# Pairwise field products: samples laid out by field on the host, and all loads in the store queue

## The chip, the cores and the metric

The kernel runs on one core of one Trainium2 chip. The metric is device time in microseconds (us) of one execution; lower is better. All times below come from runs of the kernel before and from one profiled execution of it.

## What is computed

For each of 2048 samples there is a matrix x of 32 rows (d) by 64 columns (h). For each row d the kernel forms the products of all pairs of columns i < j; there are 64 x 63 / 2 = 2016 such pairs.

```python
x = inputs.reshape(-1, F, D)                      # (2048, 32, 64)
xt = jnp.transpose(x, (0, 2, 1))
had = jnp.einsum('bhd,bmd->bhmd', xt, xt)         # 64 x 64 x 32 for each sample
had = had.reshape(B, F, D, D)                     # F = 32, D = 64
iu, ju = jnp.triu_indices(D, k=1)
return had[:, :, iu, ju].reshape(B, -1)           # 32 x 2016 for each sample
```

The reshape of `had` regroups the indices: field f of the output holds the pairs that columns 2f and 2f+1 (even and odd) form with all columns, over the 32 values of d. The input is 16.8 MB, the output 528.5 MB, both float32.

## The kernel before

The 2048 samples make 16 tiles of 128, one sample to a partition. A tile's output is cut into **units** of 8 fields, four to a tile; the first tile has six smaller and full ones (2, 2, 4, 8, 8, 8 fields). Two product buffers in SBUF take turns, so unit c may be computed when the store of unit c - 2 has landed.

Four engines work side by side, each with an instruction list of its own, and semaphores hold the order:

- ScalarE issues the loads of x into `x_row` (two slots, a tile's load as soon as the slot has been read), then `expand` makes three copies for each tile: line 103 puts the sample into field order (`even_odd`, in SBUF, 2048 elements per partition), lines 104 and 105 write the even half of each field twice in a row into `even_twice` (in PSUM, 992 and 1024 elements). Before it expands tile t, it waits until VectorE and GpSimd have finished tile t - 2.
- VectorE multiplies the rows with i < 32 (line 128, 17 instructions for each unit, about 1520 of the 2016 products of a field) from `even_twice` and `even_odd`; it waits for all three copies of a tile.
- GpSimd multiplies the other rows (line 155, 17 instructions) from `even_odd` alone; it waits for the first copy.
- SyncE waits for both halves of a unit and issues its store (line 176), a DMA of 8064 KB for a full unit. It issues nothing else. Its last wait (line 187) is for the last stores to land.

Loads go through ScalarE's DMA queue (q10 in the profile), stores through SyncE's (q1). Both are served by the same sixteen DMA engines.

Of the kernel before, what the change touches and what calls it, by code (L numbers as in the profile page):

```python
# [5 lines left out]
F32 = mybir.dt.float32  # L6
MULT = mybir.AluOpType.mult

P = 128
SLOTS = 2  # L10
BUFFERS = 2
GROUP = 8
PAD = 32
FIRST_GROUPS = (2, 2, 4, 8, 8, 8)


def interleaved(*runs):
# [17 lines left out]


def build(nc: bass.Bass, x_dram: bass.AP, out_dram: bass.AP):
    batch, D, H = x_dram.shape
    F = H // 2
    ROWS = H - 1  # L40
    row_starts = [i * (H - 1) - i * (i - 1) // 2 for i in range(ROWS + 1)]
    PAIRS = row_starts[-1]
    TILES = batch // P
    W = H - 1
    assert F == D and out_dram.shape[1] == F * PAIRS

# [11 lines left out]
    def first_unit(t):  # L58
        return 0 if t == 0 else FIRST_UNITS + (t - 1) * UNITS

    x_tiles = x_dram.rearrange("(t p) d h -> t p (d h)", p=P)
    out_tiles = out_dram.rearrange("(t p) n -> t p n", p=P)
    COPIES = 3

    with ExitStack() as ctx:  # L65
        x_rows = [ctx.enter_context(nc.sbuf_tensor(f"x_row{s}", [P, D * H], F32)) for s in range(SLOTS)]

        even_odd = [ctx.enter_context(nc.sbuf_tensor(f"even_odd{s}", [P, F * H + PAD], F32))
                    for s in range(SLOTS)]

        even_twice = ctx.enter_context(nc.psum_tensor("even_twice", [P, SLOTS, F * W + PAD], F32))
        products = [ctx.enter_context(nc.sbuf_tensor(f"products{b}", [P, GROUP * PAIRS], F32))
                    for b in range(BUFFERS)]

        sbuf_pads_set = ctx.enter_context(nc.semaphore("sbuf_pads_set"))
        psum_pads_set = ctx.enter_context(nc.semaphore("psum_pads_set"))
        x_loaded = [ctx.enter_context(nc.semaphore(f"x_loaded{s}")) for s in range(SLOTS)]
        tile_expanded = ctx.enter_context(nc.semaphore("tile_expanded"))
        upper_computed = ctx.enter_context(nc.semaphore("upper_computed"))
        lower_computed = ctx.enter_context(nc.semaphore("lower_computed"))  # L80
        unit_stored = [ctx.enter_context(nc.semaphore(f"unit_stored{b}")) for b in range(BUFFERS)]
        block = ctx.enter_context(nc.Block())

        def place(buffer, k, i, m):
            pitch = products[buffer].shape[1]
            return bass.AP(products[buffer], row_starts[i], [[pitch, P], [PAIRS, k], [ROWS - i, m], [1, ROWS - i]])

        def row_operand(slot, k, i, m):
            pitch = even_odd[slot].shape[1]
            return bass.AP(even_odd[slot], (i % D) * H + i + 1,  # L90
                           [[pitch, P], [0, k], [H + 1, m], [1, ROWS - i]])

        @block.scalar
        def _(act):
            def load(t, slot):
                act.dma_start(x_rows[slot][:, :], x_tiles[t]).then_inc(x_loaded[slot], 16)

            def expand(slot):
                by_field = x_rows[slot][:, :].rearrange("p (d f two) -> p f two d", d=D, two=2)
                even = by_field[:, :, 0, :]  # L100
                both = even_odd[slot][:, 0:F * H].rearrange("p (f two d) -> p f two d", two=2, d=D)
                twice = even_twice[:, slot, 0:F * W].rearrange("p (f w) -> p f w", w=W)
                nc.scalar.copy(both, by_field).then_inc(tile_expanded, 1)  # L103
                nc.scalar.copy(twice[:, :, 0:D - 1], even[:, :, 1:D]).then_inc(tile_expanded, 1)  # L104
                nc.scalar.copy(twice[:, :, D - 1:W], even).then_inc(tile_expanded, 1)  # L105

            for t in range(SLOTS):
                load(t, t)

            act.wait_ge(psum_pads_set, SLOTS)  # L110
            for t in range(TILES):
                slot = t % SLOTS
                act.wait_ge(x_loaded[slot], 16 * (t // SLOTS + 1))  # L113
                if t >= SLOTS:
                    act.wait_ge(upper_computed, len(upper) * first_unit(t - SLOTS + 1))
                    act.wait_ge(lower_computed, len(lower) * first_unit(t - SLOTS + 1))
                expand(slot)
                if t + SLOTS < TILES:
                    act.wait_ge(tile_expanded, COPIES * (t + 1))
                    load(t + SLOTS, slot)  # L120

        @block.vector
        def _(dve):
            def multiply(slot, fields, buffer, i, m):
                k = fields[1] - fields[0]
                first = bass.AP(even_twice, slot * (F * W + PAD) + fields[0] * W + i,
                                [[SLOTS * (F * W + PAD), P], [W, k], [1, m], [1, ROWS - i]])
                return nc.vector.tensor_tensor(place(buffer, k, i, m), first, row_operand(slot, k, i, m), MULT)  # L128

            for s in range(SLOTS):  # L130
                nc.vector.memset(even_twice[:, s, F * W:F * W + PAD], 0.0).then_inc(psum_pads_set, 1)  # L131
            dve.wait_ge(psum_pads_set, SLOTS)
            dve.wait_ge(sbuf_pads_set, SLOTS)
            for t in range(TILES):
                for n, fields in enumerate(first_plan if t == 0 else plan):
                    c = first_unit(t) + n
                    if n == 0:
                        dve.wait_ge(tile_expanded, COPIES * (t + 1))  # L138
                    if c >= BUFFERS:
                        dve.wait_ge(unit_stored[c % BUFFERS], 16 * (c // BUFFERS))  # L140
                    for i, m, follows in upper:
                        if follows is not None:
                            dve.wait_ge(upper_computed, len(upper) * c + follows + 1)
                        multiply(t % SLOTS, fields, c % BUFFERS, i, m).then_inc(upper_computed, 1)

        @block.gpsimd
        def _(pool):
            def multiply(slot, fields, buffer, i, m):
                k, r = fields[1] - fields[0], i - D
                pitch = even_odd[slot].shape[1]  # L150
                first = bass.AP(even_odd[slot], fields[0] * H + D + r + 1,
                                [[pitch, P], [H, k], [1, m], [1, ROWS - i]])
                second = bass.AP(even_odd[slot], r * H + D + r + 1,
                                 [[pitch, P], [0, k], [H + 1, m], [1, ROWS - i]])
                return nc.gpsimd.tensor_tensor(place(buffer, k, i, m), first, second, MULT)  # L155

            for s in range(SLOTS):
                nc.gpsimd.memset(even_odd[s][:, F * H:F * H + PAD], 0.0).then_inc(sbuf_pads_set, 1)  # L158
            pool.wait_ge(sbuf_pads_set, SLOTS)
            for t in range(TILES):  # L160
                for n, fields in enumerate(first_plan if t == 0 else plan):
                    c = first_unit(t) + n
                    if n == 0:
                        pool.wait_ge(tile_expanded, COPIES * t + 1)
                    if c >= BUFFERS:
                        pool.wait_ge(unit_stored[c % BUFFERS], 16 * (c // BUFFERS))
                    for i, m, follows in lower:
                        if follows is not None:
                            pool.wait_ge(lower_computed, len(lower) * c + follows + 1)
                        multiply(t % SLOTS, fields, c % BUFFERS, i, m).then_inc(lower_computed, 1)  # L170

        @block.sync
        def _(sp):
            def store(t, fields, buffer):
                f0, f1 = fields
                sp.dma_start(out_tiles[t][:, f0 * PAIRS:f1 * PAIRS],
                             products[buffer][:, 0:(f1 - f0) * PAIRS]).then_inc(unit_stored[buffer], 16)

            for t in range(TILES):
                for n, fields in enumerate(first_plan if t == 0 else plan):  # L180
                    c = first_unit(t) + n
                    sp.wait_ge(upper_computed, len(upper) * (c + 1))
                    sp.wait_ge(lower_computed, len(lower) * (c + 1))
                    store(t, fields, c % BUFFERS)
            total = first_unit(TILES)
            for b in range(BUFFERS):
                sp.wait_ge(unit_stored[b], 16 * (total // BUFFERS))


# [14 lines left out]
```

## Time and profile before

| | us |
|---|---|
| median of 3 runs | 1296.21 (1295.87 to 1296.43) |
| the profiled execution | 1295.79 |
| its span, first to last instruction | 1294.0 |
| VectorE busy | 897.2 |
| GpSimd busy | 733.2 |
| ScalarE busy | 117.5 |

The profile has a page, which sums the whole execution, and views that can be asked for a stretch or a line. The chain of work that ended last starts at the last instruction and follows back what released each step; its rows are put in order of time. A window gives the busy time of engines and the DMA share between two moments, counted from the start of the span. The DMA share is the mean busy share of the sixteen DMA engines; as a packet is counted at its start, a short window can show a little over or under the truth. A wait for several semaphores is put down to the one that came last.

### The profile page before, as it was taken

How to read it: one execution, taken by the hardware profiler on the slowest of the kernel's cores; microseconds unless marked ns; L12 is line 12 of the kernel's file. 1: busy time of each engine (PE TensorE's matmuls, PEld its weight loads, DVE VectorE, ACT ScalarE, POOL GpSimd, SP SyncE). 2: the span in 40 equal slices, each digit the busy share in tenths (PEclk: the TensorE clock that was granted, in tenths of full speed). 3: DMA queues.
4: the chain of work that ended last, by engine and by line, in shares of the span. 5: the costliest groups of instructions: out<-in, count | busy, mean ns of one | idle time of the engine just before them, and what ended most of it. 6: DMA issues, size and time to landing. Idle time of an engine off the chain costs nothing.

```text
span 1294.0 us, 2523 instructions
## 1 busy us (share of the span) xinstructions
DVE 897.2 (69%) x1124; ACT 117.5 (9%) x49; POOL 733.2 (57%) x1128
## 2 busy tenths in 40 slices
DVE  4866867767668667676676666766767767767762
ACT  4020020200102010020100202002020020200000
POOL 4764745746646556555565565654655656655751
DMA  6899999999999999999999999999999999999998
GB/s 248 361 419 443 415 444 419 449 413 447 436 423 427 435 445 415 443 408 452 417 417 427 433 416 421 435 425 414 443 421 415 447 437 425 441 421 441 421 441 363
DMA packets 11828, 545.43 MB, mean 422 GB/s; under 512 B 1312, under 2 KB 1312, under 8 KB 1312
## 3 DMA queue, kind: packets, MB, share of 16 engines
q1 hardware_dynamic: 9504, 528.49, 95.0%
q10 hardware_dynamic: 2304, 16.78, 3.3%
q14 instruction: 20, 0.16, 0.0%
HBM read 16.78 MB, written 528.48 MB: 421 GB/s over the span
## 4 chain that ended last, share of the span: by engine, by line
DMA 62%; DVE 35%; ACT 1%; issue 0%; DVEq 0%; ACTq 0%
DMA out_dram<-products 62%; DVE products L128 35%; DMA x_row<-x_dram 0%; ACT even_odd L103 0%; ACT even_twice L105 0%; ACT even_twice L104 0%; ACT L103 0%; DVEq L65 0%; DVEq L138 0%; ACTq L113 0%
## 5 line engine op out<-in xcount | busy, mean ns | idle before, releaser
L128 DVE TENSOR_TENSOR products<-even_twice,even_odd 128x704 f32<-128x704 f32 (+19 forms) x1122 | 897.1, 879 | 371.5 <-DMA out_dram<-products 358.0
L155 POOL TENSOR_TENSOR products<-even_odd 128x112 f32<-128x112 f32 (+18 forms) x1122 | 732.8, 697 | 533.3 <-DMA out_dram<-products 523.3
L103 ACT COPY even_odd<-x_row 128x2048 f32<-128x2048 f32 x16 | 58.6, 3663 | 1000.7 <-DVE products L128 1000.3
L105 ACT COPY even_twice<-x_row 128x1024 f32<-128x1024 f32 x16 | 31.0, 1938 | 0.0
L104 ACT COPY even_twice<-x_row 128x992 f32<-128x992 f32 x16 | 29.1, 1822 | 0.0
L103 ACT ACT_TABLE_LOAD x1 | 1.3, 1283 | 5.8 <-DMA x_row<-x_dram 5.8
L131 DVE MEMSET even_twice<- 128x32 f32 x2 | 0.1, 85 | 0.8 <-PEq L197 0.8
L158 POOL MEMSET even_odd<- 128x32 f32 x2 | 0.2, 124 | 0.3 <-POOLq L197 0.3
L197 POOL MEMSET const-float32-0.0<- 128x1 f32 x1 | 0.1, 98 | 0.2 <-issue 0.2
L197 POOL MEMSET const-bfloat16-1.0<- 128x1 bf16 x1 | 0.1, 101 | 0.0
L197 POOL MEMSET const-uint8-127<- 128x1 uint8 x1 | 0.1, 101 | 0.0
L197 POOL MEMSET const-float32-1.0<- 128x1 f32 x1 | 0.1, 98 | 0.0
## 6 DMA issues: line engine op xcount, KB each, us to landing
out_dram<-products SPq DMA_DIRECT2D x63, 8064.0 KB, 24.7
x_row<-x_dram ACTq DMA_DIRECT2D x16, 1024.0 KB, 25.9
out_dram<-products SPq DMA_DIRECT2D x2, 2016.0 KB, 9.5
out_dram<-products SPq DMA_DIRECT2D x1, 4032.0 KB, 11.0
```

What stands on the lines that cost most here:

```text
L103: nc.scalar.copy(both, by_field).then_inc(tile_expanded, 1)
L104: nc.scalar.copy(twice[:, :, 0:D - 1], even[:, :, 1:D]).then_inc(tile_expanded, 1)
L105: nc.scalar.copy(twice[:, :, D - 1:W], even).then_inc(tile_expanded, 1)
L128: return nc.vector.tensor_tensor(place(buffer, k, i, m), first, row_operand(slot, k, i, m), MULT)
L131: nc.vector.memset(even_twice[:, s, F * W:F * W + PAD], 0.0).then_inc(psum_pads_set, 1)
L155: return nc.gpsimd.tensor_tensor(place(buffer, k, i, m), first, second, MULT)
L158: nc.gpsimd.memset(even_odd[s][:, F * H:F * H + PAD], 0.0).then_inc(sbuf_pads_set, 1)
L197: nc = bacc.Bacc("TRN2", target_bir_lowering=False, num_devices=1)
```

## The change

On the host each sample is laid out by field before the launch: for each field first the 32 even, then the 32 odd values, the order that `even_odd` had. The loads therefore go straight into `even_odd`, which becomes one SBUF tensor with ten slots; `x_row` and the copy of line 103 are gone. GpSimd waits for the load itself, and ScalarE keeps only the two doubling copies, whose source now has unit stride. An 8-element copy at ScalarE's start (`warm`) comes ahead of its first wait for data.

All loads are issued by SyncE, in the queue of the stores: tiles 0 to 4 before the first unit's store, 5 to 8 before the second's, 9 before the third's. In tile t > 0, the load of tile t + 9 stands after the store of the tile's first unit, behind a wait for all of tile t - 1. The first tile has five units (2, 6, 8, 8, 8 fields).

```diff
-SLOTS = 2
+SLOTS = 10
 BUFFERS = 2
+DOUBLED = 2
-PAD = 32
-FIRST_GROUPS = (2, 2, 4, 8, 8, 8)
+PAD = 8
+DOUBLED_PAD = 32
+FIRST_GROUPS = (2, 6, 8, 8, 8)
+FIRST_LOADS = ((0, 1, 2, 3, 4), (5, 6, 7, 8), (9,))
...
-        x_rows = [... f"x_row{s}", [P, D * H] ...]
-        even_odd = [... f"even_odd{s}", [P, F * H + PAD] ...]
+        even_odd = ctx.enter_context(nc.sbuf_tensor("even_odd", [P, SLOTS, STRIDE], F32))
+        warm = ctx.enter_context(nc.sbuf_tensor("warm", [P, PAD], F32))
...
         @block.scalar
         def _(act):
-            def load(t, slot): ...
-            def expand(slot): ...
+            def double(t):
+                fields = even_odd[:, t % SLOTS, 0:F * H].rearrange("p (f two d) -> p f two d", two=2, d=D)
+                even = fields[:, :, 0, :]
+                twice = even_twice[:, t % DOUBLED, 0:F * W].rearrange("p (f w) -> p f w", w=W)
+                nc.scalar.copy(twice[:, :, 0:D - 1], even[:, :, 1:D]).then_inc(even_doubled, 1)
+                nc.scalar.copy(twice[:, :, D - 1:W], even).then_inc(even_doubled, 1)
+            act.wait_ge(sbuf_pads_set, 1)
+            nc.scalar.copy(warm[:, :], even_odd[:, 0, F * H:F * H + PAD]).then_inc(act_warm, 1)
+            act.wait_ge(psum_pads_set, DOUBLED)
             for t in range(TILES):
+                act.wait_ge(x_loaded[t % SLOTS], 16 * (t // SLOTS + 1))
+                if t >= DOUBLED:
+                    act.wait_ge(upper_computed, len(upper) * first_unit(t - DOUBLED + 1))
+                double(t)
...
         @block.vector
-                        dve.wait_ge(tile_expanded, COPIES * (t + 1))
+                        dve.wait_ge(even_doubled, 2 * (t + 1))
...
         @block.gpsimd
-                        pool.wait_ge(tile_expanded, COPIES * t + 1)
+                        pool.wait_ge(x_loaded[t % SLOTS], 16 * (t // SLOTS + 1))
...
         @block.sync
         def _(sp):
+            def load(t):
+                sp.dma_start(even_odd[:, t % SLOTS, 0:F * H], x_tiles[t]).then_inc(x_loaded[t % SLOTS], 16)
...
                     c = first_unit(t) + n
+                    for u in FIRST_LOADS[c] if c < len(FIRST_LOADS) else ():
+                        load(u)
+                    u = t - 1 + SLOTS
+                    if t > 0 and n == 1 and u < TILES:
+                        sp.wait_ge(upper_computed, len(upper) * first_unit(t))
+                        sp.wait_ge(lower_computed, len(lower) * first_unit(t))
+                        load(u)
                     sp.wait_ge(upper_computed, len(upper) * (c + 1))
                     sp.wait_ge(lower_computed, len(lower) * (c + 1))
                     store(t, fields, c % BUFFERS)
...
-    x = np.ascontiguousarray(r_inputs)
+    x = np.asarray(r_inputs).reshape(batch, fields, dim // 2, 2)
+    x = np.ascontiguousarray(x.transpose(0, 2, 3, 1))
```

## Rows read from the trace of the kernel before

**Rows 1.** The page: busy time with its share; DMA queues, megabytes, share.

```profile
DVE 897.2 (69%) x1124; ACT 117.5 (9%) x49; POOL 733.2 (57%) x1128
...
q1 hardware_dynamic: 9504, 528.49, 95.0%
q10 hardware_dynamic: 2304, 16.78, 3.3%
```

**Rows 2.** Chain that ended last: start us, length us, what.

```profile
0.74 4.96 DMA x_row<-x_dram
...
5.78 1.28 ACT L103
...
7.07 3.66 ACT even_odd L103
...
14.42 8.70 DVE products L128 x34
...
35.05 13.99 DVE products L128 x17
...
69.54 13.99 DVE products L128 x17
...
1039.96 24.71 DMA out_dram<-products
```

**Rows 3.** Windows at the front: stretch, length, engines' busy us, PEclk, DMA share, GB/s.

```profile
0.00:1.50 1.50, 0.12 (x2) 0.00 (x0) 0.39 (x6) 1.00 0.00 0
1.50:7.50 6.00, 0.00 (x0) 1.71 (x2) 0.00 (x0) 1.00 0.87 350
7.50:14.50 7.00, 0.08 (x1) 6.78 (x3) 3.62 (x13) 1.00 0.00 0
1.50:50.00 48.50, 31.23 (x69) 15.87 (x7) 31.04 (x73) 1.00 0.69 276
36.00:50.00 14.00, 14.00 (x18) 0.00 (x0) 14.00 (x22) 1.00 0.67 286
```

**Rows 4.** Timeline at the front: start us, length us, engine, instruction.

```profile
10.64 1.83 ACT L104 COPY even_twice<-x_row 128x992 f32<-128x992 f32 x1
10.88 9.26 POOL L155 TENSOR_TENSOR products<-even_odd 128x124 f32<-128x124 f32 x34 [9.96 <-ACT even_odd L103]
12.41 1.88 ACT L105 COPY even_twice<-x_row 128x1024 f32<-128x1024 f32 x1
```

**Rows 5.** Windows with and without loads, columns as in the windows above.

```profile
110.01:1025.95 915.94, 643.22 (x782) 79.87 (x33) 523.25 (x782) 1.00 1.00 428
1025.95:1255.54 229.59, 167.79 (x204) 14.53 (x6) 136.54 (x204) 1.00 1.00 432
...
652.00:672.00 20.00, 12.44 (x16) 0.00 (x0) 9.79 (x16) 1.00 0.99 410
...
1064.69:1140.68 75.99, 55.93 (x69) 7.26 (x3) 45.51 (x68) 1.00 1.01 435
```

**Rows 6.** DMA view of 110.01:1025.95 (twice), 1025.95:1255.54, 0:8: queues; issues, us to landing.

```profile
q10 hardware_dynamic: 1616, 11.67, 3.1%
...
out_dram<-products SPq DMA_DIRECT2D x46, 8064.0 KB, 25.4
...
out_dram<-products SPq DMA_DIRECT2D x12, 8064.0 KB, 24.0
...
x_row<-x_dram ACTq DMA_DIRECT2D x2, 1024.0 KB, 6.0
```

**Rows 7.** Who waited for whom: us in total, times, longest.

```profile
ACT even_odd L103 <- DVE products L128: 1000.3, 14, 73.6
...
SPq L183 <- POOL products L155: 1075.2, 66, 19.9
SPq L187 <- DMA out_dram<-products: 23.6, 1, 23.6
```

**Rows 8.** Line 176's instructions: ns min/median/max, first and last start us.

```profile
L176 SPq DMA_DIRECT2D out_dram<-products x66: 332/332/375, 18.8 to 1269.6; - x66
```

More of the change, by code:

```diff
@@ L37, in build @@
 def build(nc: bass.Bass, x_dram: bass.AP, out_dram: bass.AP):
-    batch, D, H = x_dram.shape
-    F = H // 2
+    batch, F, two, D = x_dram.shape
+    H = two * D
     ROWS = H - 1
@@ L43, in build @@
     TILES = batch // P
+    STRIDE = F * H + PAD
+    DOUBLED_STRIDE = F * (H - 1) + DOUBLED_PAD
     W = H - 1
@@ L59, in first_unit @@
         return 0 if t == 0 else FIRST_UNITS + (t - 1) * UNITS
-    x_tiles = x_dram.rearrange("(t p) d h -> t p (d h)", p=P)
+    x_tiles = x_dram.rearrange("(t p) f two d -> t p (f two d)", p=P)
     out_tiles = out_dram.rearrange("(t p) n -> t p n", p=P)
-    COPIES = 3
     with ExitStack() as ctx:
[L66 to L71, printed above, removed]
+        even_odd = ctx.enter_context(nc.sbuf_tensor("even_odd", [P, SLOTS, STRIDE], F32))
+        even_twice = ctx.enter_context(nc.psum_tensor("even_twice", [P, DOUBLED, DOUBLED_STRIDE], F32))
+        warm = ctx.enter_context(nc.sbuf_tensor("warm", [P, PAD], F32))
         products = [ctx.enter_context(nc.sbuf_tensor(f"products{b}", [P, GROUP * PAIRS], F32))
@@ L77, in build @@
         x_loaded = [ctx.enter_context(nc.semaphore(f"x_loaded{s}")) for s in range(SLOTS)]
-        tile_expanded = ctx.enter_context(nc.semaphore("tile_expanded"))
+        act_warm = ctx.enter_context(nc.semaphore("act_warm"))
+        even_doubled = ctx.enter_context(nc.semaphore("even_doubled"))
         upper_computed = ctx.enter_context(nc.semaphore("upper_computed"))
@@ L86, in place @@
             return bass.AP(products[buffer], row_starts[i], [[pitch, P], [PAIRS, k], [ROWS - i, m], [1, ROWS - i]])
[L88 to L91, printed above, removed]
         @block.scalar
         def _(act):
[L95 to L110, printed above, removed]
-            for t in range(TILES):
[L112 to L120, printed above, removed]
@@ L122, in _ @@
+            nc.scalar.copy(warm[:, :], even_odd[:, 0, F * H:F * H + PAD]).then_inc(act_warm, 1)
+            act.wait_ge(psum_pads_set, DOUBLED)
+            for t in range(TILES):
+                act.wait_ge(x_loaded[t % SLOTS], 16 * (t // SLOTS + 1))
+                if t >= DOUBLED:
+                    act.wait_ge(upper_computed, len(upper) * first_unit(t - DOUBLED + 1))
+                double(t)
         @block.vector
         def _(dve):
[L124 to L133, printed above, removed]
+            def multiply(t, fields, buffer, i, m):
+                k, slot = fields[1] - fields[0], t % SLOTS
+                first = bass.AP(even_twice, (t % DOUBLED) * DOUBLED_STRIDE + fields[0] * W + i,
+                                [[DOUBLED * DOUBLED_STRIDE, P], [W, k], [1, m], [1, ROWS - i]])
+                second = bass.AP(even_odd, slot * STRIDE + i * H + i + 1,
+                                 [[SLOTS * STRIDE, P], [0, k], [H + 1, m], [1, ROWS - i]])
+                return nc.vector.tensor_tensor(place(buffer, k, i, m), first, second, MULT)
@@ L134, in _ @@
+            for s in range(DOUBLED):
+                nc.vector.memset(even_twice[:, s, F * W:F * W + DOUBLED_PAD], 0.0).then_inc(psum_pads_set, 1)
+            dve.wait_ge(psum_pads_set, DOUBLED)
             for t in range(TILES):
@@ L143, in _, with multiply @@
                             dve.wait_ge(upper_computed, len(upper) * c + follows + 1)
-                        multiply(t % SLOTS, fields, c % BUFFERS, i, m).then_inc(upper_computed, 1)
+                        multiply(t, fields, c % BUFFERS, i, m).then_inc(upper_computed, 1)
         @block.gpsimd
         def _(pool):
[L148 to L154, printed above, removed]
+            def multiply(t, fields, buffer, i, m):
+                k, r, at = fields[1] - fields[0], i - D, (t % SLOTS) * STRIDE + D
+                first = bass.AP(even_odd, at + fields[0] * H + r + 1,
+                                [[SLOTS * STRIDE, P], [H, k], [1, m], [1, ROWS - i]])
+                second = bass.AP(even_odd, at + r * H + r + 1,
+                                 [[SLOTS * STRIDE, P], [0, k], [H + 1, m], [1, ROWS - i]])
                 return nc.gpsimd.tensor_tensor(place(buffer, k, i, m), first, second, MULT)
-            for s in range(SLOTS):
-                nc.gpsimd.memset(even_odd[s][:, F * H:F * H + PAD], 0.0).then_inc(sbuf_pads_set, 1)
-            pool.wait_ge(sbuf_pads_set, SLOTS)
+            nc.gpsimd.memset(even_odd[:, :, F * H:STRIDE], 0.0).then_inc(sbuf_pads_set, 1)
+            pool.wait_ge(sbuf_pads_set, 1)
             for t in range(TILES):
@@ L169, in _ @@
                             pool.wait_ge(lower_computed, len(lower) * c + follows + 1)
-                        multiply(t % SLOTS, fields, c % BUFFERS, i, m).then_inc(lower_computed, 1)
+                        multiply(t, fields, c % BUFFERS, i, m).then_inc(lower_computed, 1)
         @block.sync
         def _(sp):
+            def load(t):
+                sp.dma_start(even_odd[:, t % SLOTS, 0:F * H], x_tiles[t]).then_inc(x_loaded[t % SLOTS], 16)
             def store(t, fields, buffer):
@@ L186, in _ @@
             for b in range(BUFFERS):
-                sp.wait_ge(unit_stored[b], 16 * (total // BUFFERS))
+                sp.wait_ge(unit_stored[b], 16 * len(range(b, total, BUFFERS)))
 def kernel(r_inputs):
@@ L193 @@
     from concourse.bass_utils import run_bass_kernel_spmd
-    x = np.ascontiguousarray(r_inputs)
-    batch, fields, dim = x.shape
+    batch, fields, dim = r_inputs.shape
+    x = np.asarray(r_inputs).reshape(batch, fields, dim // 2, 2)
+    x = np.ascontiguousarray(x.transpose(0, 2, 3, 1))
     nc = bacc.Bacc("TRN2", target_bir_lowering=False, num_devices=1)
```

## The prediction

> **What bounds the kernel now.** I read the page first, then the chain that ended last, then the windows and the DMA view of single stretches. On the page the DMA engines are the only resource near full: stores take 95.0% of the sixteen engines' span and loads 3.3%, while VectorE is busy 69% of it [rows 1]. The chain says the same in time: in the steady part it alternates 13.99 us of VectorE (one unit of 8 fields) with about 25 us of waiting for a store to land, as from 1039.96 us [rows 2]. That wait is long because the other buffer's store is ahead in the queue, so compute is not what is short. A time is therefore made of three things: when the DMA engines start, how many bytes pass at what rate, and how long the engines stand without work.
>
> They stand without work at the front. From 1.5 to 50 us their share is 0.69 [rows 3], so 0.31 x 48.5 = 15.0 us are lost, most of it in two holes. From 7.5 to 14.5 us the share is 0.00: tiles 0 and 1 are loaded, but no store can exist before ScalarE has loaded its table (1.28), rearranged tile 0 (3.66) and doubled it (1.83 and 1.88), and VectorE has computed [rows 2, 4]. From 36 to 50 us it is 0.67 [rows 3]: VectorE computes the first full unit, 35.05 to 49.04 us [rows 2], while only the 4-field store is left to move.
>
> The rate has two values. From 1025.95 to 1255.54 us no load runs; twelve unit stores take 229.59 us, 19.13 us each, at 432 GB/s and a DMA share of 1.00 [rows 5, 6]. From 110.01 to 1025.95 us, with 46 unit stores, the share is 1.00 too but the rate 428 GB/s [rows 5, 6]; 46 x 19.13 = 880.0 us of the 915.94 are stores, and the other 35.9 us carry 11.67 MB of loads [rows 6], 11.1 loads: **3.2 us for a load that is mixed with stores**. At the start two loads alone pass within a window of 6.0 us at a share of 0.87 [rows 3]: 5.2 us of transfer, **2.6 us for a load by itself**.
>
> Check on the kernel before: store 3 lands at 69.5 us [rows 2]; 62 unit stores and 12 loads follow, 62 x 19.13 + 12 x 3.2 = 1224.5, which gives 1294.0, the span.
>
> **The change part by part.**
>
> Removed: 16 copies of 3.66 us (rows to field layout) and the x_row tiles. In the steady part ScalarE waited 1000.3 us for VectorE ahead of them [rows 7], so there they were free. On the path one stood, at the front, with the table load: 1.28 + 3.66 = 4.94 us [rows 2].
>
> Moved, the table load: the new 8-element copy pulls it to about 1 us, under the 4.96 us in which tile 0 is fetched [rows 2]; without that cover it would cost 1.28 us once. The doubling copies now read unit stride instead of a stride of two; no row shows such a read, so I bound a copy from 0 to 1.88 us and take the 1.83 and 1.88 of the old ones [rows 4], since these have the same count of elements and the same target.
>
> Moved, the loads: all go from ScalarE's queue to SyncE's, into which the stores go too. Issuing a store there takes 0.33 us [rows 8], so 16 loads some 5.3 us of SyncE, which waits 1075.2 us for GpSimd [rows 7]: free. The added wait ahead of a later load is for all units of tile t-1; SyncE has waited for the same counts before it stored that tile's last unit, so it passes at once. The store of the tile's second unit, VectorE and GpSimd behind it, lose the 0.33 us only, beneath the store in flight.
>
> **The new front**, all from rows. The first packets move at about 1.8 us (share 0.00 before 1.5 us, then 5.2 of 6 us [rows 3]). Loads 0 to 4 keep the engines busy to 1.8 + 5 x 2.6 = 14.8. Tile 0 lands at 5.7 as before [rows 2], if the queue works in order: two loads issued together land in a median of 6.0 us, the first after 4.96, so the second after about 7.0 [rows 2, 6], one behind the other. Doubling to 9.5; a 2-field unit on VectorE is 8.70 / 2 = 4.35 [rows 2], to 13.9; about 1.1 us from issue to first packet, as for the load (0.74 to 1.8): 15.0. Gap 0.2 us. GpSimd starts at 5.8 and needs 9.26 / 2 = 4.6 [rows 4]: earlier. Store 0 (2 of 8 fields, 4.8 us) and loads 5 to 8 (10.4) fill the engines to 30.2. The 6-field unit lies two thirds of the way from 4.35 (two fields) to 13.99 (eight), 10.8: its store comes at 24.7, cover 4.4 us after the 1.1. It and load 9 (14.3 + 2.6) last to 47.1; unit 2 is done at 38.7, cover 7.3. Unit 3 waits for store 1 (landed about 45), done at 59.0, first packet 60.1 against 66.2, cover 6. From then on the cover is 19.13 - 13.99 - 1.1 - 0.2 for landing (store 3: 49.04 + 1.1 + 19.13 = 69.3, landed 69.5), some 3.8 us, as now, and 2.6 more in tiles with a load. GpSimd does the same units with less busy time than VectorE, 733.2 us against 897.2 [rows 1], so it stays second. Both holes close.
>
> **The sum.** Start 1.8. Ten early loads that run in blocks, 10 x 2.6 = 26. Six later loads, each one block between two stores of the same queue: no row shows that order; the bounds are 2.6 (alone) and 3.2 (mixed packet by packet), and I take 2.9, the middle, since one load among stores of one queue is neither. 17.4. Stores: 16 tiles x 4 = 64 unit stores x 19.13 = 1224.3. Gap 0.2. Landing of the last store and the end, as now (the last store is issued at 1269.6 us [rows 8] and the wait for it, 23.6 us [rows 7], ends near 1293.5, of 1294.0): 0.2 + 0.5 = 0.7. Span 1270.4, against 1294.0. The profiled execution took 1295.79 beside its span of 1294.0, 1.8 more, and the median of the runs is 0.4 above that: 1270.4 + 1.8 = 1272.2 for the execution, 1272.6 for the median. I forecast **1272.6 us**, 1.8% faster.
>
> Its own range: below, a store at 75.99 / 4 = 19.0 us, as in the quickest tile [rows 5], takes 64 x 0.13 = 8.3 off, and loads that ran at the stores' 432 GB/s, 1.05 MB in 2.43 us, would take 16 x 0.17 = 2.7 more, since nothing excludes less than 2.6 with a start-up in it: 1261.6. Above, 3.2 for the six loads adds 1.8, and the copies and the gap at the front up to 1: 1275.4.
>
> The Trainium skill, "DMA: Bandwidth & Descriptors", section Issuing engines are not separate DMA queues, speaks against a part of this gain: DMAs from several issuing engines run on the same sixteen and interleave, and the choice of queue saves only issue time. By it the choice of queue would leave the price of a load at 3.2, which is rival A. The lower rate with loads agrees that they interleave [rows 5]; no run here shows loads in the stores' queue.
>
> **The rivals.**
> A. *Only the holes close.* Every load, the early ones too, costs 3.2, because loads and stores of different engines still overlap and the loss is not one of the queue's order. 1.8 + 16 x 3.2 + 1224.3 + 0.2 + 0.7 = 1278.2, time 1280.4. For it: from 652 to 672 us, with a load, the rate is 410 GB/s at a share of 0.99 [rows 5], so the loss is in the packets, not in gaps. Against it: the first five loads have no store to meet.
> B. *Slower.* One queue that holds both directions must empty the engine at each change from loading to storing. The new order has 17 such changes (five loads, store, four, store, one, then six single loads). The dearest price from rows is a whole isolated trip, 4.96 - 2.6 = 2.4 us [rows 2]: 17 x 2.4 = 40.8, span 1311.2, time 1313. It decides from (1294.0 - 1270.4) / 17 = 1.4 us a change. Against it: now each load puts 8 packets per engine (128 rows over sixteen) among store packets, so up to 16 changes, and costs 0.6 us more than alone, 0.04 a change; the share stays 1.00 [rows 5].
> C. *The five first loads don't land in order* but share the engines: tile 0 lands at 14.8, doubling to 18.5, store 0 at 24.0 and a hole of 9 us returns: span 1279.4, time 1282. Against it the two landings above. That the queue takes fewer DMAs than it is given (the change then doing less than it says) costs nothing: even with two at a time, load 4 is issued at about 10 us, before store 0.
>
> **How the numbers follow.** Forecast 0.80, A 0.10, C 0.05, B 0.05. A measurement of this kernel tells 0.2%, 2.6 us, from no change. Forecast, A and C are all faster; of B, 0.03 is slower, 0.01 within 0.2%, and 0.01 a price so small that it is still faster: faster 0.96, same 0.01, slower 0.03. The range must take in the forecast's 1261.6 to 1275.4 and A's 1280.4: 1262 to 1281.
>
> **What would show it.** Right: the first VectorE product near 9.5 us and the first store near 14; the DMA share from 2 to 50 us at 0.97 or more; VectorE's unit still 13.99; span 1260 to 1274. A would show as a full front and a rate of some 410 to 420 GB/s round each load; B as a share under 1.00 behind each load; C as a first product near 18 us. I am wrong if a unit store without loads doesn't take 19.1 us again, or if a hole opens behind the 6-field unit.

## The result, and the profile after

The changed kernel takes 1274.76 us (median of 4 runs, 1273.91 to 1275.78) against 1296.32 us beside it: a ratio of 0.9835, with a 95% interval of 0.9817 to 0.9852. The forecast was 1272.6 us in a range of 1262 to 1281. The profiled execution took 1275.04 us, its span is 1273.2 against 1294.0, so 20.8 us of span went.

The page of the changed kernel: busy time, DMA share in 40 slices, and queues.

```profile
DVE 895.7 (70%) x1107; ACT 32.4 (3%) x34; POOL 730.6 (57%) x1110
...
DMA  9999999999999999999999999999999999999998
...
q1 hardware_dynamic: 11664, 545.26, 99.6%
...
L99 ACT COPY even_twice<-even_odd 128x992 f32<-128x992 f32 x16 | 15.8, 989 | 1064.4 <-DVE products L121 1060.4
L100 ACT COPY even_twice<-even_odd 128x1024 f32<-128x1024 f32 x16 | 16.1, 1009 | 0.0
```

VectorE and GpSimd do what they did [rows 1]; one DMA queue now carries everything, and the first of the 40 slices is full. A doubling copy takes 0.99 and 1.01 us; it was 1.83 and 1.88 [rows 4].

The front of the changed kernel in its timeline (start, length, engine, instruction; in brackets the idle time ahead and its releaser):

```profile
0.73 1.28 ACT L104 ACT_TABLE_LOAD   x1 [0.73 <-PEq L201]
...
0.74 2.56 SPq L165 DMA_DIRECT2D even_odd<-x_dram  x5
...
5.75 0.99 ACT L99 COPY even_twice<-even_odd 128x992 f32<-128x992 f32 x1 [3.53 <-DMA even_odd<-x_dram]
...
7.79 28.96 DVE L121 TENSOR_TENSOR products<-even_twice,even_odd 128x252 f32<-128x252 f32 x51 [6.85 <-ACT even_twice L100]
...
12.20 0.35 SPq L169 DMA_DIRECT2D out_dram<-products  x1
...
22.89 0.34 SPq L169 DMA_DIRECT2D out_dram<-products  x1
...
45.53 13.98 DVE L121 TENSOR_TENSOR products<-even_twice,even_odd 128x1008 f32<-128x1008 f32 x17 [8.78 <-DMA out_dram<-products]
```

The table load lies under the first load, tile 0 lands at 5.7 us although five loads are queued, and the first product comes at 7.79 us instead of 14.42 [rows 2]. VectorE runs 51 instructions, three units, without a pause, and then waits for the DMA engines as in the steady part.

Store 2, the first full unit's, lands at 66.99 us by the chain:

```profile
36.78 30.21 DMA out_dram<-products
```

Windows of the changed kernel (columns as in rows 3). The first is the front, the second two unit stores without a load, the third 24 unit stores with six loads, the last 34 unit stores without.

```profile
1.50:50.00 48.50, 33.43 (x56) 4.58 (x6) 29.44 (x56) 1.00 1.03 428
67.02:105.04 38.02, 27.95 (x34) 1.93 (x2) 22.74 (x34) 1.00 1.00 434
105.04:583.88 478.84, 335.48 (x408) 11.60 (x12) 272.97 (x408) 1.00 1.00 429
583.88:1234.69 650.81, 475.26 (x578) 13.53 (x14) 386.69 (x578) 1.00 1.00 432
```

From 1.5 to 50 us the DMA share is 1.03 (packets count at their start), where it was 0.69 [rows 3]. A unit store without loads takes 650.81 / 34 = 19.14 us, as it did [rows 5]. The third window gives 478.84 - 24 x 19.14 = 19.5 us for six loads, 3.2 us each, what a load cost when it was mixed with the stores.

### The profile page after: what moved, and what is told of

Read it like the earlier page. It is cut to its first block, busy times and chain, and to the rows that moved or that the text cites. A ratio compares the mean times of both kernels' runs of the same rounds, so it can differ in the third digit from the quotient of the medians.

```text
span 1273.2 us, 2477 instructions
## 1 busy us (share of the span) xinstructions
DVE 895.7 (70%) x1107; ACT 32.4 (3%) x34; POOL 730.6 (57%) x1110
## 4 chain that ended last, share of the span: by engine, by line
DMA 61%; DVE 36%; ACT 0%; issue 0%; DVEq 0%; ACTq 0%
DMA out_dram<-products 61%; DVE products L121 36%; DMA even_odd<-x_dram 0%; ACT even_twice L99 0%; ACT even_twice L100 0%; DVEq L70 0%; DVEq L130 0%; ACTq L108 0%
## 5 line engine op out<-in xcount | busy, mean ns | idle before, releaser
L121 DVE TENSOR_TENSOR products<-even_twice,even_odd 128x976 f32<-128x976 f32 (+18 forms) x1105 | 895.6, 887 | 352.1 <-DMA out_dram<-products 345.3
L146 POOL TENSOR_TENSOR products<-even_odd 128x112 f32<-128x112 f32 (+17 forms) x1105 | 730.2, 704 | 515.1 <-DMA out_dram<-products 510.2
L99 ACT COPY even_twice<-even_odd 128x992 f32<-128x992 f32 x16 | 15.8, 989 | 1064.4 <-DVE products L121 1060.4
L100 ACT COPY even_twice<-even_odd 128x1024 f32<-128x1024 f32 x16 | 16.1, 1009 | 0.0
## 6 DMA issues: line engine op xcount, KB each, us to landing
even_odd<-x_dram SPq DMA_DIRECT2D x16, 1024.0 KB, 14.8
```

The lines of the kernel that those rows point to most:

```text
L100: nc.scalar.copy(twice[:, :, D - 1:W], even).then_inc(even_doubled, 1)
```

## The experiments

Each kernel below is the changed kernel with an edit, timed beside the kernel before. The theory: the gain is the DMA engines' idle time at the front, filled by loads that are there early. Its rivals: the shorter path to the first product, and the queue the loads stand in.

### Two slots in place of ten

```diff
-SLOTS = 10
+SLOTS = 2
-FIRST_LOADS = ((0, 1, 2, 3, 4), (5, 6, 7, 8), (9,))
+FIRST_LOADS = ((0, 1),)
```

> The changed kernel with two operand slots in place of ten: loads 0 and 1 ahead of the first store, every later load one tile ahead, still in the store queue; layout, table load and front path of the changed kernel stay. If the gain is the filling of the DMA engines at the front (theory), two holes return: from 7.0 us (two loads done) to 13.3 (first store's first packet), 6.3 us, and from 18.1 to 24.0 behind the first store, 5.9 us; with eight more loads single at some 3.2 us instead of 2.7, 4 us more: span 1273.2 + 16 = 1289 us, between 1284 and 1291. If the gain is the shorter path to the first product (rival), which stays, the span is 1273 to 1277 us.

Measured: 1291.9 us, span 1290.0, ratio to the kernel before 0.9967 (0.9954 to 0.9979). Its windows behind the two first loads, behind the first store, and of the whole front:

```profile
7.00:13.00 6.00, 5.39 (x19) 2.44 (x3) 6.00 (x18) 1.00 0.15 62
18.00:23.50 5.50, 5.50 (x10) 0.00 (x0) 5.50 (x10) 1.00 0.00 0
1.50:50.00 48.50, 39.54 (x63) 4.58 (x6) 35.50 (x66) 1.00 0.80 339
```

Both holes are where they were computed, with VectorE and GpSimd busy in them. Host layout, short front path and store queue together are worth 4.3 us (1296.2 to 1291.9); the ten slots are worth the other 17.1 (to 1274.76). Not all of that is holes: the share of the front fell from 1.03 to 0.80, which is 11 us of 48.5. The rest goes with the loads, of which eight more now stand single: the packets of all sixteen took 49.5 us an engine in this run's trace and 44.0 in the changed kernel's, 5.5 us more. The path to the first product as the main cause has fallen.

### All loads in ScalarE's queue

```diff
         @block.scalar
+            for u in range(5):
+                load(u)
...
                 double(t)
+                if t == 1:
+                    for u in range(5, SLOTS):
+                        load(u)
+                if t >= 2 and t - 2 + SLOTS < TILES:
+                    act.wait_ge(lower_computed, len(lower) * first_unit(t - 1))
+                    load(t - 2 + SLOTS)
...
```

SyncE's loads, and its wait ahead of the late ones, are gone. The places are near those of the changed kernel but not the same: loads 5 to 9 are issued together once tile 1 is doubled, and load 10 lands at 111 us, not 127.

> The changed kernel with all its loads, ten slots ahead at the same moments, issued by ScalarE in its own queue. Theory: the front stays full and a late load costs about the same mixed (3.2 us) as it did in the store queue in the changed kernel (3.2 us by the chain), so the span is 1272 to 1275 us. Rival, the store queue is what saves: the six late loads and the five that now meet the first stores cost up to 0.6 us more each and the stores wait between their packets, span 1278 us or more.

Measured: 1273.8 us (1271.39 to 1274.43), span 1272.3, ratio 0.9823 (0.9808 to 0.9838): not to be told from the changed kernel. Its front is as full (share 1.02 in the first row), and its unit store without loads is 19.07 us (572.05 / 30 in the second):

```profile
1.50:50.00 48.50, 34.87 (x58) 5.35 (x6) 30.79 (x58) 1.00 1.02 420
...
661.69:1233.74 572.05, 419.35 (x510) 11.60 (x12) 341.12 (x510) 1.00 1.00 433
```

So where single loads are concerned, the queue is not what saves.

### A later first product

Tile 0's doubling copies are made four times over, so that VectorE starts later.

```diff
-                double(t)
+                for r in range(4 if t == 0 else 1):
+                    if r:
+                        act.wait_ge(even_doubled, 2 * r)
+                    double(t)
...
-                        dve.wait_ge(even_doubled, 2 * (t + 1))
+                        dve.wait_ge(even_doubled, 2 * (t + 4))
```

> The changed kernel with the two doubling copies of tile 0 made four times, one set after the other, so that the first product comes some 6.2 us later (three more sets of 2.0 us and a semaphore each). Theory: the first store's packets came at about 13.3 us while loads 0 to 4 keep the engines busy to 14.9, so 1.6 us of the delay are hidden and 4.6 show: span 1277.8 us, and all later stores are covered by the loads behind the first. Rival, the front path is the limit: the whole 6.2 shows, 1279.4 us. Rival, the queued loads hide any such delay: 1273 us.

Measured: 1279.26 us (spans of the four runs 1277.0 to 1278.9, the longest of them profiled), ratio 0.9871 (0.9856 to 0.9886); 4.5 us above the changed kernel. VectorE's first product comes at 13.65 us, 5.86 later:

```profile
13.65 28.97 DVE L124 TENSOR_TENSOR products<-even_twice,even_odd 128x252 f32<-128x252 f32 x51 [12.71 <-ACT even_twice L100]
```

and its window from 13 to 20 us has a share of 0.43, so 4.0 us of hole, with none later:

```profile
13.00:20.00 7.00, 6.35 (x20) 2.41 (x3) 6.42 (x14) 1.00 0.43 179
```

Of the delay 5.86 - 4.5 = 1.4 us are hidden (1.9 by the window), near the 1.6 computed, and the rest shows. By the times alone the theory (1277.8) and the first rival (1279.4) can't be told apart, since both lie near the runs; the hole of 4.0 us, less than the delay of 5.9, is what speaks for the theory. The first five loads cover the front with little to spare: 1.6 us.

### The first tile's units of before

```diff
-FIRST_GROUPS = (2, 6, 8, 8, 8)
+FIRST_GROUPS = (2, 2, 4, 8, 8, 8)
```

> The changed kernel with the first tile's units of before (2, 2, 4, 8, 8, 8 fields in place of 2, 6, 8, 8, 8), loads in the same places of the store queue. Theory: unit 3 (8 fields) waits for the second store, which lands at about 35.9 us behind loads 5 to 8, and takes 14 us of VectorE, so its first packet comes at 51 us, while the third store (4 fields) ends at 47: a hole of 4 us, span 1277 us. Rival, ten queued loads are cover enough whatever the units: 1273 us.

Measured: 1278.1 us, ratio 0.986 (0.9845 to 0.9874), 3.3 us above the changed kernel. The chain and a window show the hole: VectorE computes the first full unit until 49.94 us, and from 45 to 52 us the share is 0.53, 3.3 us lost. The queued loads don't replace the 6-field unit, whose store is what covers the full unit behind it.

```profile
16.49 19.44 DMA out_dram<-products
...
35.95 13.99 DVE products L121 x17
```

```profile
45.00:52.00 7.00, 7.00 (x11) 0.00 (x0) 6.37 (x11) 1.00 0.53 226
```

### What a late load costs

These runs go after the 3.2 us that a single load costs in the store queue too. For each store, the trace records when each of the sixteen DMA engines counts its part as landed; the time from the first to the last of them I call the spread. In the changed kernel it grew from 0.96 us (67 us) over 1.62 (184 us) to 3.95 (504 us) and stayed near that.

The first run leaves out the loads of tiles 10 to 15.

```diff
-                    u = t - 1 + SLOTS
-                    if t > 0 and n == 1 and u < TILES:
-                        sp.wait_ge(upper_computed, len(upper) * first_unit(t))
-                        sp.wait_ge(lower_computed, len(lower) * first_unit(t))
-                        load(u)
...
-                act.wait_ge(x_loaded[t % SLOTS], 16 * (t // SLOTS + 1))
+                act.wait_ge(x_loaded[t % SLOTS], 16)
...
```

GpSimd's wait for its operand changes in the same way.

> The changed kernel without the loads of tiles 10 to 15: these tiles are computed again from the operands of tiles 0 to 5, everything else stays. In the changed kernel the time between the first and the last landing of a store's sixteen engines grew from 1 to 4 us while the six late loads passed, and a unit store went from 19.01 to 19.14 us. Theory, the late loads drive the engines apart: the spread stays under 1.5 us, a unit store stays at 19.0 us to the end, and the span is 1273.2 - 6 x 3.2 - 45 x 0.13 = 1248 us. Rival, the engines drift apart by themselves and the loads cost only their bytes, 2.43 to 2.6 us each: spread and 19.14 return, span 1258 us.

Measured: 1255.78 us, ratio 0.9689 (0.9675 to 0.9702), span 1254.0. Six loads cost 1274.76 - 1255.78 = 19.0 us, 3.16 each. But the theory's other half fell: the spread grows without any load, from 0.80 us (105 us) over 2.52 (392 us) and 3.72 (583 us) to 3.96 (680 us), and a unit store takes 19.14 us in the first window already (497.56 / 26) and 613.13 / 32 = 19.16 in the second. So the span came between the theory's 1248 us and the rival's 1258: the theory had the price right, the rival the spread.

```profile
104.82:602.38 497.56, 363.50 (x442) 11.60 (x12) 296.05 (x442) 1.00 1.00 433
602.38:1215.51 613.13, 447.37 (x544) 13.53 (x14) 364.31 (x544) 1.00 1.00 431
```

The second run keeps all loads and puts the six late ones in one block.

```diff
-                    u = t - 1 + SLOTS
-                    if t > 0 and n == 1 and u < TILES:
+                    if t == SLOTS - 1 and n == 1:
                         sp.wait_ge(upper_computed, len(upper) * first_unit(t))
                         sp.wait_ge(lower_computed, len(lower) * first_unit(t))
-                        load(u)
+                        for u in range(SLOTS, TILES):
+                            load(u)
```

> The changed kernel with the loads of tiles 10 to 15 in one block behind the first store of tile 9, in place of one in each of the tiles 1 to 6. Theory, a single load between stores costs 3.2 us and drives the engines apart, a load in a block costs 2.7 as the first ten did: 6 x 0.5 = 3 us less, and 28 unit stores ahead of the block keep 19.01 in place of 19.14, 2 us less (there the changed kernel already paid): span 1268 us. Rival, the price and the spread come with the number of loads and not with their places: 1273 us.

Measured: **1271.01 us** (1270.64 to 1271.51), ratio 0.9806 (0.9792 to 0.9819), span 1269.7: faster than both kernels. A load costs (1271.01 - 1255.78) / 6 = 2.54 us. The window of the two unit stores that the block stands between shows the same: 53.69 - 2 x 19.14 = 15.4 us, 2.57 a load. Of the theory's gain the part that a block saves came, 0.6 us a load; the 2 us from quicker stores ahead of it did not, as these took 19.14 us too.

```profile
718.06:771.75 53.69, 27.96 (x35) 1.94 (x2) 22.78 (x34) 1.00 1.01 424
```

The third run is the same block in ScalarE's queue (the kernel with all loads there, and the loads of tiles 10 to 15 issued together at the start of tile 7).

> The kernel with all loads in ScalarE's own queue (ten slots) with the loads of tiles 10 to 15 issued in one block at the start of tile 7. Each load's packets then alternate with the stores' for a longer stretch. Theory, mixing by packet costs 2.9 to 3.2 us a load and a block in the other queue saves nothing: span 1272 us, as with single loads in that queue. Rival, any block of loads costs 2.7 each: 1269 us.

Measured: 1273.93 us, ratio 0.9828 (0.9815 to 0.9842): (1273.93 - 1255.78) / 6 = 3.0 us a load. In a block the queue matters: alternating with the stores' packets (the six take from 544 to 678 us) a load keeps the price of mixing. This block also came some 190 us earlier than the one in the store queue, and no run has the two in the same place.

The block of six was also later than the single loads. The fourth run moves the single loads later and leaves them single.

```diff
-                    u = t - 1 + SLOTS
-                    if t > 0 and n == 1 and u < TILES:
+                    u = t + 6
+                    if t > 3 and n == 1 and u < TILES:
```

> The changed kernel with the six single loads of tiles 10 to 15 moved three tiles later (one in each of the tiles 4 to 9 in place of 1 to 6), still one between two stores. The block of six was both later and a block. Theory, it is the block that saves, since a single load meets engines that stand up to 4 us apart and some of them read while the others write: 1275 to 1276 us, as the changed kernel or a little above. Rival, it is the later place that saves: 1271 to 1272 us.

Measured: 1275.64 us (1275.42 to 1276.22), ratio 0.9843 (0.983 to 0.9857). It is the block that saves, not the place.

The last two, on one chip, ask whether load 9, single at the front, is dear too, and whether the gain of the block was one of chips. The first adds this edit to the block of six; the second is the changed kernel as it is.

```diff
-FIRST_LOADS = ((0, 1, 2, 3, 4), (5, 6, 7, 8), (9,))
+FIRST_LOADS = ((0, 1, 2, 3, 4), (5, 6, 7, 8, 9))
```

> The kernel with the six late loads in one block, and load 9 moved up behind load 8, so that no load stands single: blocks of five, five and six. Theory, a single load costs 0.6 us more than one in a block: 1271.0 - 0.6 = 1270.4 us, and no hole at the front, since the first store then has 2.6 us more behind it. Rival, only loads that run beside full stores late in the kernel are dear: 1271.0 us.

> The changed kernel itself, unaltered, beside the three blocks on the same chip. Theory: 1274.8 us again, some 4 us above the three blocks. Rival, the gain of the block of six was a difference between chips or calls: within 1 us of the three blocks.

Measured: three blocks 1271.09 us (1271.07 to 1271.31), the changed kernel again 1275.13 (1274.04 to 1276.11). The 4 us of the late block stand; the 0.6 us expected of load 9 did not show, so where it is it costs nothing extra that could be seen.

Where the price of a late single load lies can be read from its packets (8 KB each), set beside the spread of its own sixteen landings:

```
                     landed at us   spread us   mean packet us
changed, load 9            48.0        0.97        0.310
changed, load 10          126.6        0.89        0.314
changed, load 11          206.3        1.95        0.329
changed, load 12          285.9        2.94        0.340
changed, load 13          366.1        3.70        0.397
changed, load 14          446.0        3.24        0.460
changed, load 15          525.9        3.38        0.420
block of six      739.7 to 752.7   3.07 to 3.74    0.324
```

While the engines land within 1 us of each other, a single load's packet takes 0.31 us. When the spread is near 3 us, longer than the 2.5 us of a load, a packet takes 0.34 to 0.46 us; in the later singles (tiles 4 to 9) it took 0.36 to 0.46. In the block the spread is as large, but only the last load, the one ahead of the next store, has slow packets (0.390 us); the five before it have 0.309 to 0.315. So the price goes with the spread and with a store right behind the load. The spread is not all of it: loads 4 and 8, the last of the two blocks at the front, took 0.342 and 0.361 us at spreads of 0.86 and 0.68.

What slows the packets stays open. That some engines read while others write, as the run with later singles supposed, isn't enough: in ScalarE's queue the five late single loads took 0.309 us a packet, each beside two to four storing engines on average, and the second to fifth load of the block there 0.309 to 0.310 beside eleven to twelve. In the run with the block there the price lies in the stores' packets instead: from 545 to 680 us they took 2.453 us on average, against a median of 2.380; over that stretch this is 3.5 us more an engine, about what the six loads cost above their bytes.

## Why the prediction was right, point by point

- **The bound.** Right: the DMA share is 1.00 in the windows of the steady part shown, VectorE's unit is 13.98 to 13.99 us as before [rows 2], a unit store without loads 19.14 against the 19.13 assumed.
- **The holes.** Right, and the main part of the gain: 15.0 us lost at the front became none. The run with two slots puts two holes back, the second of them earlier than in the kernel before (18 to 23.5 us, behind the first store). I laid the first hole of the kernel before, 7.5 to 14.5 us, to a store that came too late; what the two slots showed is that a shorter path alone still leaves a hole there, so it was the lack of loads as much.
- **The front's working.** Tile 0 landed at 5.7 us in order, as assumed, so rival C fell. The doubling copies were bounded by 0 and 1.88 us and taken at the old 1.83 and 1.88; with unit stride they take 0.99 and 1.01. (The old stride was named wrongly: neighbouring values of d lay 64 elements apart in `x_row`; two is the step between fields.) So the first product came at 7.79 us, not 9.5, the first store at 12.2, not 13.9, and in place of a gap of 0.2 us there was a cover of 1.6, with which the run with the later first product agrees. Unit 2 was done at 36.8 us (38.7 worked out) and store 1 had landed by 45.5 (45).
- **Early loads, 2.6 us.** Store 2 landed at 67.0 us, with ten loads and two units' worth of stores behind it: 67.0 - 1.8 - 0.2 - 2 x 19.01 = 27.0 us for ten, 2.7 each. That is one microsecond more than forecast, but it isn't in the loads: their packets took 26.0 us an engine, 2.6 a load. It is the spread, a term that the sum lacked: the first engine lands store 2 at 66.0 us, the last at 67.0.
- **Late loads, 2.9 us.** This is the term that was mis-sized. I took the middle between 2.6 and 3.2, on the ground that a load between two stores of one queue is neither alone nor mixed. They cost 3.2, some 1.8 us more in all. The six loads' packets took 18.1 us an engine, where 0.309 us a packet would make 14.8: most of what they cost above that lies in the loads' own packets, and why these are slow stays open. The price also grew: load 10, while the spread was under 1 us, cost 2.4 to 2.7 us (40.69 us from 105.04 to 145.73, less two stores at 19.14 or at 19.01), so 3.2 is the mean of the six. As a mean rival A's price held, and its sign, 410 to 420 GB/s round a load, was there at load 14 (412 GB/s at a share of 1.00 from 437.54 to 465.15 us) and not yet at load 10 (432). What the Trainium skill says in "DMA: Bandwidth & Descriptors", section Issuing engines are not separate DMA queues, that the choice of queue saves only issue time, held too: the run with the loads in ScalarE's queue took the same time. It holds for single loads alone; a block of six cost 2.54 us a load in the store queue and 3.0 in the other.
- **The sum.** The profiled span is 1273.2 against 1270.4; the microsecond at store 2 and the late loads explain 1.0 + 1.8 = 2.8 us of that. The terms close to within some tenths; a store came at 19.14 us, and at 19.01 where the spread was still small, against 19.13.
- **Rival B.** A price of 1.4 us for each change of direction was its point. A late load costs 3.2 us and has two changes, which leaves 0.35 us a change above the bytes at 2.5, and the share stayed at 1.00. It fell.

## What to carry to other kernels

Where the DMA engines are the bound, look for the stretches in which they have nothing to do and fill them with transfers that are due later; the shorter path to the first result is worth only what the engines then don't have queued. The filling needs slots, and the size of the first units must still be chosen so that each store covers the unit behind it. In this kernel loads in the stores' queue were cheaper in a block than one by one: six loads in a block cost 2.54 us each, six single ones 3.16.

## What the runs showed of the hardware

In the course of a run of stores some of the sixteen DMA engines fall behind the others, without any load. With no late loads the spread went from 0.80 us (105 us) to 3.72 (583 us), 2.9 us over 25 unit stores, 0.12 us each. It is the work of a few: of the store that landed at 564 us thirteen engines finished between 560.4 and 561.1 us, and the other three at 562.2, 563.2 and 564.1. That agrees with two other numbers: the median packet of a full store (64,512 bytes) takes 2.38 us, 8 of them 19.04 us for a store, while a unit store takes 19.14 by the chain, which waits for the last engine. (Packet times and landings are from the trace's records.) At some 3.95 us the spread stops growing; that is about the cover of 3.8 us that was worked out, beyond which the faster engines would have to wait for the next store. That this is what stops it was not tried. The spread is also paid at the end: of the last store in the changed kernel fourteen engines land from 1269.0 to 1269.3 us, the last at 1272.8. Why an engine is slower stays open, as the trace doesn't tell the engines apart.

A ScalarE copy from SBUF to PSUM of 1024 elements per partition took 1.01 us at unit stride and 1.88 [rows 4] where neighbouring elements lay 64 elements apart.
